# A transformer block on eight cores: TensorE dummies in the first pauses, and the first stage in another order

## Chip, cores and metric

One Trainium2 chip, eight cores, each with its own share of the batch. The time is that of the device, in microseconds (us), and it is that of the slowest of the eight cores.

## What is computed

One block with two parts. The first is cross-attention: the layernorm of x (batch 32, 64 channels, 256 positions) gives the queries, a second input c gives keys and values; eight heads of eight channels, rotary embedding on queries and keys, softmax over 256 positions. The second is a mixture of experts: eight gated experts with 176 hidden units, of which the best two by a router's score are weighted by a softmax.

```
x = x + tanh(g_xattn) * (Wo softmax(rope(Wq ln(x) + bq) rope(Wk c + bk) / sqrt(8)) (Wv c + bv) + bo)
y = ln(x);  w = softmax over the top 2 of (y Wg)
x = x + tanh(g_ffn) * sum over e of w[e] * (silu(y W1[e]) * (y W2[e])) W3[e]
```

## The kernel before

Each core has four batch elements, as two pairs (p = 0, 1); a pair fills the 128 partitions with 2 x 64 channels. The order of the work is written out by hand, engine by engine, with semaphores between the engines; each engine runs its own list in order.

**Loads.** SP (SyncE) issues, one behind the other on one queue: `xc` of pair 0 (x and c, L226), `wp` (five projection matrices, for k, k swapped, q, q swapped and v, L227), `tab` (rope tables, biases, the identity, the output projection, L228), `xc` of pair 1 (L229), and then four pieces of the experts' weights.

**First stage.** TensorE begins with seven matmuls of zeros into a PSUM bank that nobody reads (`warm`, L272; WARM_START, L196). Then it projects k of pair 0 (two matmuls, each shown as two rows of the profile, L277), q of pair 0 (waits for `x_normed[0]`), k of pair 1 (waits for its `xc`) and v (L290). VectorE (DVE) takes the layernorm's statistics (L694, L698), fills `kM`'s buffer 1 with zeros (L856), normalises x (`norm_x`, L702), waits for `tab` and does the rope on k and then q of pair 0 (L709, L714), with the rounding rest `lo` of q (L718). ScalarE (ACT) rounds k and q to their high part (`kq_hi`, L633, L637); GpSimd (POOL) gives k's rest (L997). GpSimd also gives the layernorm's inverse root (L942, L944), clears `vE`, the tile of v (L991, 128x2048), and later does the norm and the rope of pair 1.

**Attention.** The heads are worked on in eight groups (n = 0 to 7) of four heads. A group needs: `stack_k`, `stack_q` (selection matmuls, L309, L319), copies by ScalarE and, through SP's queue, small DMAs that place k's heads in a masked tile `kM` (`mask_k`, L244; group 0 is masked by ScalarE and VectorE instead); four `score` steps (L334), whose row maxima VectorE takes (`row_max`, L747); `add_max` (L344), which puts the maxima beside q; ScalarE's copy `copy_qm` (L573); four transposed score steps `score_t` (L358) with ScalarE's exponentials (L579); and `weigh` (L372), the product with v. Rows of ones in `kM`'s three buffers are written by ScalarE (`ones`, L612). A small product with bv (L459) stands on TensorE between `stack_q(0)` and `stack_k(1)`.

**Second part.** For each pair: residual, layernorm (GpSimd's inverse root again), a turn of x by TensorE (`turn_x2`, L386), the up-projections (L394), the turn of h (L431) and the down-projection (L441). GpSimd splits all expert weights into a high and a low part as they come in (L970 to L983); of the down weights it rounds the first piece (L979) ahead of the second layernorm's inverse root.

Of the kernel before, what the change touches and what calls it, by code (L numbers as in the profile page):

```python
# [21 lines left out]
ALU = mybir.AluOpType  # L22
# [8 lines left out]
P = 128  # L31
PAIRS = B // 2
GH = 4
# [26 lines left out]
A_ALL = A_GATES + 2  # L60
# [25 lines left out]
def build(nc, xc_in, w_proj, table, w_up, w_down, out):  # L86
    xc_d = xc_in.rearrange("(n b) c t -> n (b c) t", b=2)
    o_d = out.rearrange("(n b) c t -> n (b c) t", b=2)
    with ExitStack() as stack:
# [12 lines left out]
        wp = sb("wp", [P, 5, P])  # L102
# [4 lines left out]
        wo, gts = tab[:, A_WO:A_WO + C + 1], tab[:, A_GATES:A_GATES + 2]  # L107
# [88 lines left out]
        WARM_START = 7  # L196
# [28 lines left out]
        def _(sp):  # L225
# [10 lines left out]
            def mask_k(n):  # L236

                sp.wait_ge(q_copied, n + 1)
                if n < KBUF:
                    sp.wait_ge(k_ones, GH * (n + 1))  # L240
# [27 lines left out]
        def _(pe):  # L268
# [19 lines left out]
            def project_v(p):  # L288
                for s in range(TC):
                    mm = pe.matmul(pv_bank[:, p * T + s * P:p * T + (s + 1) * P], ct[:, p, s * P:(s + 1) * P], wp[:, 4, :],  # L290
                                   start=True, stop=True)
                mm.then_inc(v_proj, 1)
# [156 lines left out]
            project_k(0, st_bank[0])  # L449
            for r in range(2):  # L450
                project_q(0, st_bank[1], r)
            project_k(1, aux)
            project_v(0)
            stack_k(0)
            project_v(1)
            stack_q(0)
            pe.wait_ge(rope[0], 5)
# [3 lines left out]
            stack_k(1)  # L461
            stack_q(1)
            score(0, 0)
            score(0, 1)
# [36 lines left out]
            weigh(last - 2)  # L501
            score_t(last - 1, 3)
            add_max(last)
            score_t(last, 0)
            score_t(last, 1)
            turn_x2(0)
# [37 lines left out]
        def _(act):  # L544
# [81 lines left out]
            ones(1, (k_zeroed, 2), 0)  # L626
            ones(1, (k_zeroed, 2), 1)
# [3 lines left out]
            nc.scalar.activation(tg[:], gts[:], ACT.Tanh).then_inc(tanh_g, 1)  # L631
            act.wait_ge(rope[0], ROPE_K)
            nc.scalar.activation(kq_hi[:, 0, 0, :], rot_a[:, 0, 0, :], ACT.Identity).then_inc(k_hi0, 1)  # L633
            ones(1, (k_zeroed, 2), 2)
            ones(1, (k_zeroed, 2), 3)
# [4 lines left out]
            copy_q(0)  # L640
            copy_kq(1)
            copy_rope(0)
            for j in range(GH):
                ones(2, (k_zeroed2, 1), j)
# [18 lines left out]
            expo(last - 1, 2)  # L663
            expo(last - 1, 3)
            copy_qm(last)
# [25 lines left out]
        def _(dve):  # L691
# [13 lines left out]
            def rotate():  # L705
# [21 lines left out]
                nc.vector.tensor_copy(ident_r[:], ident).then_inc(ident_ready, 1)  # L727
                lo(1)

# [74 lines left out]
            def route(p):  # L804

                col = [rt[:, i, p:p + 1] for i in range(6)]
                dve.wait_ge(dexp_done, p + 1)
# [280 lines left out]
```

## Time and profile before

| | |
|---|---|
| median of 3 runs | 84.45 us (84.26 to 84.67) |
| the profiled execution's own time | 84.17 us |
| its span, on the slowest core (core 6) | 82.4 us |
| spans of the eight cores | 80.4 to 82.4 us |
| busy on core 6 | PE 89%, DVE 71%, ACT 52%, POOL 57% of the span |
| chain that ended last | PE 69%, DVE 15%, issue 5%, DMA 4%, ACT 3% |

The span goes from the first to the last instruction of a core; the 1.77 us between 82.4 and 84.17 lie around it. A row of the timeline reads: start, length, engine, line, operation, output <- input, shapes, how many instructions are merged; in brackets how long the engine stood idle before it, and what ended that.

### The profile page before, as it was taken

The numbers are of one execution on the slowest core, as the hardware profiler recorded it, in microseconds if no ns is written. First come the engines' busy times: TensorE is split into PE (matmuls) and PEld (weight loads), VectorE is DVE, ScalarE is ACT, GpSimd is POOL, SyncE is SP. The second block draws the span as 40 slices with busy tenths as digits, with TensorE's granted clock in tenths as the row PEclk, the third lists the DMA queues.
The fourth block names the chain that finished last, engine by engine and source line by source line (L and its number), as shares of the span: only waits on it lengthen the run. The fifth ranks groups of instructions, "written<-read, shape, count | busy, mean of one in ns | idle before, by whom it ended". The sixth has DMA issues, their size and how long they took to land.

```text
span 82.4 us, 1633 instructions; the slowest of 8 cores (80.4 to 82.4 us)
## 1 busy us (share of the span) xinstructions
PE 73.3 (89%) x535; PEld 59.7 (72%) x535; DVE 58.4 (71%) x141; ACT 43.2 (52%) x92; POOL 47.1 (57%) x56
## 2 busy tenths in 40 slices
PE   4966999697699999999899969999989999999970
PEld 1243789586596968695667546967969999999950
DVE  5389576678676849993988863779997888388520
ACT  6818524787887787778646654551134222134200
POOL 7658301899999999999997626006689900000000
PEclk9999999999999999999999999999999999999999
DMA  0989970000101526175016940000000000001001
GB/s 5 271 198 278 278 264 3 0 24 24 36 12 44 141 90 173 61 201 200 18 28 192 330 186 4 8 0 0 0 0 0 8 0 0 0 0 64 0 0 64
DMA packets 3607, 6.60 MB, mean 80 GB/s; under 512 B 624, under 2 KB 1552, under 8 KB 3600
## 3 DMA queue, kind: packets, MB, share of 16 engines
q1 hardware_dynamic: 3600, 6.51, 26.4%
q8 instruction: 4, 0.07, 0.3%
q14 instruction: 3, 0.02, 0.1%
HBM read 5.55 MB, written 0.26 MB: 71 GB/s over the span
## 4 chain that ended last, share of the span: by engine, by line
PE 69%; DVE 15%; issue 5%; DMA 4%; ACT 3%; DVEq 0%; ACTq 0%
PE pv_bank L372 10%; PE s_bank L334 9%; PE st_bank L358 9%; PE s_bank L394 7%; PE stk_bank L394 6%; PE pv_bank L441 5%; PE aux L441 5%; DMA xc<-in_xc_dram 4%; PE st_bank L277 4%; PE st_bank L431 2%; DVE mpl L747 2%; DVE xn L702 2%; DVE h L836 2%; PE aux L277 2%; PE pv_bank L290 2%
## 5 line engine op out<-in xcount | busy, mean ns | idle before, releaser
L747 DVE TENSOR_REDUCE mpl<-s_bank 128x2 fp32r<-128x512 f32 x32 | 20.7, 682 | 7.2 <-PE s_bank L334 7.0
L579 ACT ACTIVATE probs<-st_bank 128x512 f32<-128x512 f32 x32 | 18.5, 598 | 8.3 <-PE st_bank L358 7.6
L334 PE MATMUL s_bank<-kM,kqS 128*128 128x256 f32 x64 | 13.6, 297 | 1.4 <-DVE mpl L747 1.3
L358 PE MATMUL st_bank<-qM,kM 128*128 128x256 f32 x64 | 13.2, 290 | 1.4 <-ACT qM L573 1.3
L974 POOL TENSOR_TENSOR wup_lo<-w_raw,wup_hi 128x704 fp32r<-128x704 f32 (+1 forms) x8 | 13.7, 1712 | 0.7
L358 PEld LDWEIGHTS st_bank<-qM,kM 128*128 128x128 f32 x64 | 9.8, 189 | 2.7 <-ACT qM L573 1.7
L334 PEld LDWEIGHTS s_bank<-kM,kqS 128*128 128x128 f32 x64 | 9.6, 189 | 2.5 <-issue 2.3
L372 PE MATMUL pv_bank<-probs,vE 128*32 128x256 f32 x128 | 8.6, 385 | 0.0
L983 POOL TENSOR_TENSOR wdn_lo<-w_raw,wdn_hi 128x704 fp32r<-128x704 f32 x4 | 6.8, 1701 | 1.7 <-DVE oT L763 1.5
L604 ACT ACTIVATE hT_hi<-st_bank 128x512 fp32r<-128x512 f32 (+1 forms) x6 | 3.4, 562 | 7.0 <-PE st_bank L431 6.9
L979 POOL TENSOR_SCALAR wdn_hi<-w_raw 128x704 fp32r<-128x704 f32 x4 | 3.1, 779 | 6.6 <-DVE oT L763 5.5
L970 POOL TENSOR_SCALAR wup_hi<-w_raw 128x704 fp32r<-128x704 f32 (+1 forms) x8 | 6.3, 790 | 0.0
L612 ACT ACTIVATE kM<-kM 32x256 fp32r<-32x256 f32 x12 | 5.0, 413 | 2.2 <-DVE kM L856 2.0
L372 PEld LDWEIGHTS pv_bank<-probs,vE 128*32 128x32 f32 x128 | 3.3, 109 | 2.6 <-ACT probs L579 0.2
L597 ACT ACTIVATE rot_a<-s_bank 128x352 f32<-128x352 f32 x4 | 1.8, 462 | 5.5 <-PE s_bank L394 5.5
L844 DVE TENSOR_TENSOR hT_lo<-st_bank,hT_hi 128x512 fp32r<-128x512 f32 (+1 forms) x6 | 3.8, 639 | 1.2 <-ACT hT_hi L604 1.2
L942 POOL TENSOR_SCALAR veps<-mv 128x1 f32<-128x1 f32 x4 | 0.9, 224 | 6.3 <-DVE mv L698 5.4
L272 PE MATMUL s_bank<-zeros_b 128*128 128x512 bf16 x7 | 3.2, 631 | 1.2 <-DVE zeros_b L851 1.2
L394 PE MATMUL s_bank<-wup_hi,xT_hi 128*128 128x352 f32 (+1 forms) x16 | 4.2, 342 | 0.0
L394 PE MATMUL stk_bank<-wup_hi,xT_hi 128*128 128x352 f32 x16 | 4.1, 339 | 0.0
L394 PE MATMUL s_bank<-wup_hi,xT_lo 128*128 128x352 f32 (+1 forms) x16 | 3.9, 324 | 0.0
L394 PE MATMUL s_bank<-wup_lo,xT_hi 128*128 128x352 f32 (+1 forms) x16 | 3.9, 324 | 0.0
(141 smaller groups left out, 174.7 us busy)
## 6 DMA issues: line engine op xcount, KB each, us to landing
w_raw<-in_w_up_dram SPq DMA_DIRECT2D x6, 352.0 KB, 3.5
w_raw<-in_w_down_dram SPq DMA_DIRECT2D x4, 352.0 KB, 4.3
w_raw<-in_w_up_dram SPq DMA_DIRECT2D x2, 356.0 KB, 7.4
kM<-kqS SPq DMA_DIRECT2D x28, 24.0 KB
xc<-in_xc_dram SPq DMA_DIRECT2D x2, 256.0 KB, 4.9
tab<-in_table_dram SPq DMA_DIRECT2D x1, 360.0 KB, 5.3
wp<-in_w_proj_dram SPq DMA_DIRECT2D x1, 320.0 KB, 3.9
out_dram<-res SPq DMA_DIRECT2D x2, 128.0 KB, 1.7
```

The lines of the kernel that those rows point to most:

```text
L277: pe.matmul(to[:, r * T:(r + 1) * T], wp[:, 2 * i + r, :], src, start=True, stop=True).then_inc(done, 1)
L334: mm = pe.matmul(s_bank[h % 2][:, t * T:(t + 1) * T], kqS[:, n % 2, 0, t * P:(t + 1) * P], kM[:, n % KBUF, h, :], start=True, stop=True)
L358: mm = pe.matmul(st_bank[h % 2][:, s * T:(s + 1) * T], kM[:, n % KBUF, h, s * P:(s + 1) * P], qM[:, n % 2, :], start=True, stop=True)
L372: mm = pe.matmul(pv_bank[Q * j:Q * j + Q, 0:T], vE[:, p, s, e, b * GH + j, :], probs[:, n % 2, j, s, :], start=(e == 0 and s == 0), stop=( ...
L394: mm = pe.matmul(to, a[i](k), b[j](k), start=(first and n == 0 and k == 0), stop=(last and n == 2 and k == KD - 1))
L441: mm = pe.matmul(y_bank[p][:, 0:T], a[:, j % HBUF, i * P:(i + 1) * P], w[:, b0 + i, :], start=(b0 + i == 0 and m == 0), stop=(b0 + i == FC ...
L579: nc.scalar.activation(probs[:, n % 2, h, :, :].rearrange("p s t -> p (s t)"), st_bank[h % 2][:], ACT.Exp, scale=SCALE).then_inc(exp_done, 1)
L612: nc.scalar.activation(kM[rows, buf, j, :], kM[rows, buf, (j + 1) % GH, :].bitcast(F32), ACT.Identity, bias=1.0).then_inc(k_ones, 1)
L747: nc.vector.tensor_reduce(mpl[:, n % 2, :, Q * h + MROW:Q * h + MROW + 1].rearrange("p t o -> p (t o)"), s_bank[h % 2][:].rearrange("p (t ...
L970: nc.gpsimd.tensor_scalar(up_piece(wup_hi, i), load_raw(i), 1.0, 0.0, ALU.mult, ALU.add).then_inc(up_rounded, 1)
L974: nc.gpsimd.tensor_tensor(up_piece(wup_lo, i), load_raw(i), up_piece(wup_hi, i).bitcast(F32), ALU.subtract).then_inc(up_split, 1)
L983: nc.gpsimd.tensor_tensor(dn_piece(wdn_lo, i), load_raw(UP_LOADS + i), dn_piece(wdn_hi, i).bitcast(F32), ALU.subtract).then_inc(dn_split, 1)
```

## The change

- TensorE: nine zero matmuls at the start, and one each in three later places (behind k of pair 0, behind v of pair 0, ahead of `stack_q(0)`). The product with bv moves behind `score(0, 1)`.
- The matrix of v comes with `tab`; `wp` has four matrices. `project_v` waits for `tab`.
- GpSimd waits for the norm of x of pair 0 before it clears `vE`.
- ScalarE writes all ones of buffer 2 early, those of buffer 1 in between, and takes over a small scaling (`tgh`).
- VectorE takes pair 1's statistics inside the rope of pair 0, and copies the identity later; a small operation with bv moves behind the fourth row maximum.
- In the last group `add_max` and `copy_qm` come one step earlier, and `turn_x2(0)` stands ahead of `score_t(last, 1)`.

```diff
-        wp = sb("wp", [P, 5, P])
+        wp = sb("wp", [P, 4, P])
-        wo, gts = tab[:, A_WO:A_WO + C + 1], tab[:, A_GATES:A_GATES + 2]
+        wo, gts, wv = tab[:, A_WO:A_WO + C + 1], tab[:, A_GATES:A_GATES + 2], tab[:, A_WV:A_WV + P]
-        WARM_START = 7
+        WARM_START, WARM_X, WARM_K, WARM_Q = 9, 1, 1, 1
@@ SyncE, mask_k @@
                 if n < KBUF:
-                    sp.wait_ge(k_ones, GH * (n + 1))
+                    sp.wait_ge(k_ones, GH * KBUF)
             def project_v(p):
+                pe.wait_ge(tab_in, 16)
@@ TensorE, the order @@
             project_k(0, st_bank[0])
+            warm(WARM_X)
             for r in range(2):
                 project_q(0, st_bank[1], r)
             project_k(1, aux)
             project_v(0)
+            warm(WARM_K)
             stack_k(0)
             project_v(1)
+            warm(WARM_Q)
             stack_q(0)
+            stack_k(1)
+            stack_q(1)
+            score(0, 0)
+            score(0, 1)
             pe.wait_ge(rope[0], 5)
             for b in range(2):
                 mm = pe.matmul(st_bank[1][b * C:(b + 1) * C, 0:1], wo[:, 0:C], wo[:, C:C + 1], start=True, stop=True)
             mm.then_inc(bv_projected, 1)
-            stack_k(1)
-            stack_q(1)
-            score(0, 0)
-            score(0, 1)
             score(0, 2)
...
             weigh(last - 2)
+            add_max(last)
             score_t(last - 1, 3)
-            add_max(last)
             score_t(last, 0)
+            turn_x2(0)
             score_t(last, 1)
-            turn_x2(0)
             weigh(last - 1)
@@ ScalarE @@
             for j in range(GH):
                 ones(0, (k_zeroed, 1), j)
-            ones(1, (k_zeroed, 2), 0)
-            ones(1, (k_zeroed, 2), 1)
+            for j in range(GH):
+                ones(2, (k_zeroed2, 1), j)
             select(0, slice(0, 3, 2))
             select(1, slice(0, 4, 3))
             select(2, slice(1, 3))
             nc.scalar.activation(tg[:], gts[:], ACT.Tanh).then_inc(tanh_g, 1)
+            ones(1, (k_zeroed, 2), 0)
             act.wait_ge(rope[0], ROPE_K)
             nc.scalar.activation(kq_hi[:, 0, 0, :], rot_a[:, 0, 0, :], ACT.Identity).then_inc(k_hi0, 1)
+            ones(1, (k_zeroed, 2), 1)
             ones(1, (k_zeroed, 2), 2)
-            ones(1, (k_zeroed, 2), 3)
+            act.wait_ge(tanh_g, 1)
+            nc.scalar.activation(tgh[:], tg[:, 1:2], ACT.Identity, scale=0.5).then_inc(tanh_g, 1)
             act.wait_ge(rope[0], ROPE_Q)
             nc.scalar.activation(kq_hi[:, 0, 1, :], rot_a[:, 0, 1, :], ACT.Identity).then_inc(q_hi0, 1)
             mask_k(0, 0)
             mask_k(0, 1)
             copy_q(0)
+            ones(1, (k_zeroed, 2), 3)
             copy_kq(1)
             copy_rope(0)
-            for j in range(GH):
-                ones(2, (k_zeroed2, 1), j)
             copy_rope(1)
...
             expo(last - 1, 2)
+            copy_qm(last)
             expo(last - 1, 3)
-            copy_qm(last)
             expo(last, 0)
@@ VectorE, in rotate() @@
                 add(1, 5)
-                nc.vector.tensor_copy(ident_r[:], ident).then_inc(ident_ready, 1)
+                norm_stats(1)
                 lo(1)
+                norm_moments(1)
...
             rotate()
             mask_k(0, 2)
-            norm_stats(1)
-            norm_moments(1)
             mask_k(0, 3)
+            nc.vector.tensor_copy(ident_r[:], ident).then_inc(ident_ready, 1)
             dve.wait_ge(mpl_zeroed, 1)
             row_max(0, 0)
             row_max(0, 1)
+            row_max(0, 2)
+            row_max(0, 3)
             dve.wait_ge(tanh_g, 1)
             dve.wait_ge(bv_projected, 1)
-            nc.vector.tensor_scalar(tgo[:], st_bank[1][:, 0:1], bias[4], tg[:, 0:1], ALU.add, ALU.mult)
-            nc.vector.tensor_scalar(tgh[:], tg[:, 1:2], 0.5, None, ALU.mult).then_inc(gates_ready, 1)
-            row_max(0, 2)
-            row_max(0, 3)
+            nc.vector.tensor_scalar(tgo[:], st_bank[1][:, 0:1], bias[4], tg[:, 0:1], ALU.add, ALU.mult).then_inc(gates_ready, 1)
@@ GpSimd @@
             inverse_root(0, ln1, root1, mv, veps, rstd)
+            pool.wait_ge(x_normed[0], 1)
             nc.gpsimd.memset(vE[:], 0.0).then_inc(v_ones, 1)
```

## Rows read from the trace of the kernel before

**Rows 1.** All cores: span and mean granted TensorE clock.
```profile
core 2: 81.4 us, clock 1.000
core 3: 81.2 us, clock 1.000
core 4: 81.9 us, clock 0.979
core 5: 81.6 us, clock 0.979
core 6: 82.4 us, clock 0.998
core 7: 80.4 us, clock 0.998
```

**Rows 2.** Timeline of core 6, TensorE, 0 to 20 us.
```profile
1.18 3.17 PE L272 MATMUL s_bank<-zeros_b 128*128 128x512 bf16 x7 [1.18 <-DVE zeros_b L851]
5.10 2.08 PE L277 MATMUL st_bank<-xc,wp 128*128 128x256 f32 x4 [0.75 <-DMA wp<-in_w_proj_dram]
7.87 2.07 PE L277 MATMUL st_bank<-xn,wp 128*128 128x256 f32 x4 [0.69 <-DVE xn L702]
...
14.82 0.64 PE L334 MATMUL s_bank<-kM,kqS 128*128 128x256 f32 x4
```

**Rows 3.** Timeline of core 2, TensorE, 0 to 20 us.
```profile
5.17 1.13 PE L277 MATMUL st_bank<-xc,wp 128*128 128x256 f32 x4 [0.82 <-DMA wp<-in_w_proj_dram]
7.02 1.13 PE L277 MATMUL st_bank<-xn,wp 128*128 128x256 f32 x4 [0.72 <-DVE xn L702]
8.54 1.13 PE L277 MATMUL aux<-xc,wp 128*128 128x256 f32 x4 [0.39 <-DMA xc<-in_xc_dram]
9.51 0.61 PE L290 MATMUL pv_bank<-wp,xc 128*128 128x128 f32 x4
...
11.88 0.28 PE L459 MATMUL st_bank<-tab 128*64 128x1 f32 x4
...
12.67 0.63 PE L334 MATMUL s_bank<-kM,kqS 128*128 128x256 f32 x4
```

**Rows 4.** Timeline of core 4, TensorE: the projection of q.
```profile
7.72 1.59 PE L277 MATMUL st_bank<-xn,wp 128*128 128x256 f32 x4 [1.83 <-DVE xn L702]
```

**Rows 5.** Timeline of core 3, TensorE: the projection of k.
```profile
6.17 1.13 PE L277 MATMUL st_bank<-xc,wp 128*128 128x256 f32 x4 [1.83 <-DMA wp<-in_w_proj_dram]
```

**Rows 6.** Timeline of core 6, all engines: norm of x, vE's clearing, second norm.
```profile
5.87 1.80 POOL L991 MEMSET vE<- 128x2048 f32 x1
5.96 1.86 DVE L702 TENSOR_SCALAR xn<-xc,mv,rstd 128x256 f32<-128x256 f32 x1
...
47.70 0.41 DVE L783 TENSOR_SCALAR xn<-x,mv,rstd 128x256 f32<-128x256 f32 x1 [0.71 <-POOL rstd L944]
```

**Rows 7.** Timeline of core 2, VectorE, rope of pair 0.
```profile
7.73 0.48 DVE L709 SCALAR_TENSOR_TENSOR rot_a<-st_bank,tab 128x256 f32<-128x256 f32 x1 [0.77 <-DMA tab<-in_table_dram]
...
11.09 0.43 DVE L718 TENSOR_TENSOR kq_lo<-rot_a,kq_hi 128x256 fp32r<-128x256 f32 x1 [0.35 <-ACT kq_hi L637]
```

**Rows 8.** Timeline of core 2, GpSimd: rest of k.
```profile
9.60 0.73 POOL L997 TENSOR_TENSOR kq_lo<-rot_a,kq_hi 128x256 fp32r<-128x256 f32 x1 [2.49 <-ACT kq_hi L633]
```

**Rows 9.** The page's costliest groups: ones of kM.
```profile
L612 ACT ACTIVATE kM<-kM 32x256 fp32r<-32x256 f32 x12 | 5.0, 413 | 2.2 <-DVE kM L856 2.0
```

**Rows 10.** Waits of core 2, 17 to 47 us (total, times, longest).
```profile
PE stk_bank L309 <- POOL kq_lo L962: 0.2, 1, 0.2
```

**Rows 11.** Timeline of core 2, last group, 43 to 51 us.
```profile
45.59 0.78 POOL L979 TENSOR_SCALAR wdn_hi<-w_raw 128x704 fp32r<-128x704 f32 x1 [2.33 <-DMA w_raw<-in_w_down_dram]
...
47.36 0.41 DVE L783 TENSOR_SCALAR xn<-x,mv,rstd 128x256 f32<-128x256 f32 x1 [1.37 <-POOL rstd L944]
...
47.54 0.74 PE L358 MATMUL st_bank<-qM,kM 128*128 128x256 f32 x4 [0.79 <-ACT qM L573]
```

**Rows 12.** Timeline of core 6, TensorE, last group.
```profile
48.54 0.74 PE L358 MATMUL st_bank<-qM,kM 128*128 128x256 f32 x4 [0.79 <-ACT qM L573]
```

More of the change, by code:

```diff
@@ L59 @@
 A_GATES = A_WO + C + 1
-A_ALL = A_GATES + 2
+A_WV = A_GATES + 2
+A_ALL = A_WV + P
 LOAD = 2 * CW
@@ L288, in project_v @@
             def project_v(p):
+                pe.wait_ge(tab_in, 16)
                 for s in range(TC):
-                    mm = pe.matmul(pv_bank[:, p * T + s * P:p * T + (s + 1) * P], ct[:, p, s * P:(s + 1) * P], wp[:, 4, :],
+                    mm = pe.matmul(pv_bank[:, p * T + s * P:p * T + (s + 1) * P], ct[:, p, s * P:(s + 1) * P], wv,
                                    start=True, stop=True)
@@ L807, in route @@
                 dve.wait_ge(dexp_done, p + 1)
+                dve.wait_ge(tanh_g, 2)
                 nc.vector.tensor_scalar(col[2], col[1], 1.0, None, ALU.add).then_inc(gate[p], 1)
@@ L1054 @@
     iota = _np.broadcast_to(_np.arange(E, dtype=_np.float32)[None, :], (P, E))
-    table = _np.concatenate([rope_tables(), biases, _np.eye(P, dtype=_np.float32), iota, w_o, gates], axis=1)
+    table = _np.concatenate([rope_tables(), biases, _np.eye(P, dtype=_np.float32), iota, w_o, gates, w_proj[:, 4]], axis=1)
+    w_proj = w_proj[:, 0:4]
     ups = [a["L0_ffn_W" + n].reshape(E * HID, KD, P) for n in "12"]
```

## The prediction

> **What bounds the kernel now.** The page comes first: TensorE (PE) is busy 89% of the span, and most of the chain that ended last is PE. That says where the time lies, not what can go. So I read the spans of the cores next, because the slowest core is the time: 80.4 us to 82.4 us [rows 1]. All cores run the same program; core 6 loses 2.0 us to core 7 somewhere.
>
> TensorE's timeline shows where. On core 6 the four rows of k's projection take 2.08 us and those of q 2.07 us [rows 2]; on core 2 the same rows take 1.13 us each [rows 3]. That is the lower of TensorE's two clock levels (1.2 GHz) against the higher (2.4 GHz). Core 6 reaches the first `score` at 14.82 us [rows 2], core 2 at 12.67 us [rows 3]: 2.15 us lost in one stage. Core 4 is between: it fell back after standing idle for 1.83 us, and q's rows took 1.59 us [rows 4]. So now the slowest core is one whose TensorE stayed at 1.2 GHz in the first stage, and the idle times there (0.75 and 0.69 us on core 6 [rows 2]) are what the dummies would fill.
>
> From the first `score` to the end of the span core 6 needs 82.4 - 14.82 = 67.6 us, core 2 81.4 - 12.67 = 68.7 us [rows 1 to 3]. The second is longer, so a core that starts sooner does not keep all of it.
>
> Then I asked what bounds the first stage where the clock is high already. VectorE's rope on core 2 waits for `tab` until 7.73 us, and from there to the rest of q at 11.09 us it runs nearly without a stop [rows 7]; k of pair 1 waits for its own load until 8.54 us [rows 3]. Loads set this stage, and the change moves 64 KB from `wp` into `tab`, so that the bytes ahead of `tab`'s end stay the same.
>
> **The change, part by part.** The sum is made against the profiled execution: span 82.4 us, time 84.17 us, 1.77 us around the span. The median of the runs shown, 84.45 us, is 0.28 us above.
>
> *Dummies and clock.* Seven dummies take 3.17 us [rows 2], so 0.45 us each at 1.2 GHz and, by the ratio of 1.13 to 2.08, about 0.23 us at the higher level. Nine reach to about 5.2 us, when core 6's weights land (5.10 us [rows 2]); with the one behind k, TensorE has no idle time from 1.2 us until q is ready. I expect the high level on all cores by the time q is projected. Core 6 then reaches `score` at about core 2's 12.67 us: between 0 (nothing changes) and 2.15 us, taken 2.15. Its span would be about that of core 2, 81.4 us, which is then the slowest. This term is 82.4 - 81.4 = 1.0 us. The load of `wp` gets a fifth smaller; I take nothing for that. Where the weights land before the dummies end, up to two dummies (0.9 us) delay k; the wait for `tab` hides it, without that cover it would count.
>
> *The norm of x.* It took 1.86 us beside GpSimd's clearing of `vE` (5.87 to 7.67 us), while the same operation later takes 0.41 us [rows 6]. So 1.45 us shorter, or nothing if the 1.86 us are its own. On core 2 q's projection waited 0.72 us for it [rows 3], but its rope can't start before `tab`: 0 for the end. `vE` is then cleared about 0.5 us later; GpSimd stood idle 2.49 us before its next step, k's rest [rows 8], which covers that. If that cover were gone, `stack_k(0)` would be late by as much.
>
> *Order of the first stage, on core 2's path.* The bv product leaves: 0 to 0.28 us gained [rows 3]. The dummies behind v and ahead of `stack_q(0)` stand there instead: 0 to 2 x 0.23 us lost; k's rest and q's rest are awaited anyway, so mostly hidden. ScalarE has ones (0.41 us each [rows 9]) ahead of k's and q's rounding: 0 to 0.2 us lost each way, as the rope takes as long. VectorE's statistics of pair 1 fill the 0.35 us in which it waits for ScalarE [rows 7], where the identity's copy stood too; queued behind them is q's rest. Between -0.28 and +0.6 us; taken -0.1, near the row of bv, because the waits cover the rest. Priced at nothing: `project_v`'s wait for `tab` (7.73 us [rows 7] against v at 9.51 us [rows 3]; 1.8 us of cover, behind it the whole PE list); SP's wait for all ones (the last stands on ScalarE ahead of the copy for which SP waits anyway); the small bv operation behind the row maxima; `tgh` on ScalarE; ones of buffer 2 early (ScalarE waits for `tab` then).
>
> *GpSimd's chain.* Pair 1's statistics come earlier, so its norm and rope end earlier; on core 2 `stack_k(4)` waited 0.2 us for that rope [rows 10]. Between 0 and 0.2 us; taken -0.2, since the norm comes about 1 us sooner.
>
> *Last group.* `score_t(7, 0)` stood idle 0.79 us for `copy_qm` [rows 11, 12]; `add_max` one step earlier takes up to 0.7 us of it away. But `turn_x2(0)`, now ahead of `score_t(7, 1)`, needs the second norm. On core 6 that ended at 48.11 us, 0.43 us before `score_t(7, 0)` [rows 6, 12]; on core 2 at 47.77 us, 0.23 us after it, because GpSimd waited 2.33 us for the down weights [rows 11]. So core 6 would gain 0.6 us, core 2 next to nothing. 0 to 0.6 us; taken -0.2, nearer to core 2, as that is the kind of core that ends last.
>
> *Sum.* -1.0 - 0.1 - 0.2 - 0.2 = -1.5 us. 84.17 - 1.5 = 82.67 us; I say 82.7 us, and don't add the 0.28 us of the median, as runs differ most by which cores start at the low clock.
>
> The Trainium skill ("TensorE: Matmul & The Clock Gate", Part 1) says that for modelling the ramp of the clock costs under 1% of a typical kernel's span. Here rows 2 and 3 show 2.15 us, 2.6% of 82.4; by the page at most 0.8 us would be there to gain.
>
> **The rivals.**
> 1. *A core stays at 1.2 GHz all the same.* On core 3 the weights landed only at 6.17 us, after 1.83 us of idling [rows 5]; nine dummies leave about 1 us of that. Against: core 3 was at the high level there. Such a core would be like core 4, 81.9 us [rows 1], less the 0.5 us of the other terms: 81.4 + 1.77 = 83.2 us, up to 83.7 us with the median's 0.28 and no gain in the last group.
> 2. *The ramp is worth less.* The first stage of the slow cores is set by loads and VectorE, not by the clock; of 2.15 us only 0.8 us comes off core 6, and nothing else moves: 84.45 - 0.8 = 83.65 us. For it: the later stretch of core 2 is 1.1 us longer than core 6's. This is also the outcome if the skill's rule above holds.
> 3. *Slower: the dummies only cost.* If idling is not what kept core 6 low, it stays at 1.2 GHz until the first `score`, and three dummies of 0.45 us stand on its path: +1.35 us, less 0.28 us for bv: 84.17 + 1.05 = 85.2 us. It decides once one core in eight is still low at 11 us. Against: core 4 fell just after its idle time [rows 4], and core 6 rose after a stretch without any.
> 4. *The last group and the first stage give all.* The slowest is like core 3 (81.2 us [rows 1]), with 0.28 + 0.2 + 0.6 us off: 80.1 + 1.77 = 81.9 us.
>
> That the norm is no faster at all is no rival in time: `tab` hides it.
>
> **How the numbers follow.** Forecast 0.60, rival 1 0.17, rival 2 0.08, rival 3 0.06, rival 4 0.09. Only rival 3 is slower, and only a tail of rivals 1 and 2 lies within 0.5% of 84.45 us (0.42 us, about what a measurement of this kernel can tell from no change): 0.07. So faster 0.87, same 0.07, slower 0.06. The range: down to rival 4 with a little more, 81.7 us; up over rivals 1 and 2 to 83.8 us; left out are rival 3 and the tails.
>
> **What would show it.** Right: on all cores q's four rows take about 1.1 us; the norm of x takes about 0.4 us, `vE`'s clearing begins after it; the first rope operation still waits for `tab` at about 7.7 us; the first `score` comes at 12.3 to 12.7 us on all cores; spans differ by under 1 us. `turn_x2(0)` waits for the second norm on cores whose down weights land late. Wrong: a core with 2 us for q's rows; the rope waiting for GpSimd or ScalarE; `stack_k(0)` waiting behind a dummy for more than 0.25 us; an idle time of 0.8 us still ahead of `score_t(7, 0)`.

## The result, and the profile after

| | before | changed |
|---|---|---|
| median of 14 runs each | 84.45 us | 83.9 us |
| ratio, 95% interval | | 0.9941 (0.9914 to 0.9969) |
| profiled execution: time, slowest span | 84.17, 82.4 us | 83.76, 81.9 us |

The ratios, here and below, leave disturbed runs out; the medians don't. The change saves about 0.5 us where the sum had 1.5 us. The first view is that of all cores, as in [rows 1]: span and mean granted clock.

```profile
core 0: 79.8 us, clock 1.000
core 1: 81.9 us, clock 1.000
core 2: 78.8 us, clock 1.000
core 3: 80.6 us, clock 0.997
core 4: 79.2 us, clock 1.000
core 5: 81.5 us, clock 1.000
core 6: 80.6 us, clock 1.000
core 7: 80.4 us, clock 0.999
```

Six cores end by 80.6 us, where one did before (cores 0 and 1, not among [rows 1], took 81.3 and 81.1 us), yet the slowest ends only 0.5 us earlier: the cores stand 3.1 us apart, where they stood 2.0 us apart. So the question is what holds core 1 (and 5) back. Core 1's TensorE in the first stage, the rows that answer to [rows 2, 3]:

```profile
1.18 4.02 PE L273 MATMUL s_bank<-zeros_b 128*128 128x512 bf16 x9 [1.18 <-DVE zeros_b L860]
4.99 1.23 PE L278 MATMUL st_bank<-xc,wp 128*128 128x256 f32 x4
...
6.66 1.13 PE L278 MATMUL st_bank<-xn,wp 128*128 128x256 f32 x4 [0.22 <-DVE xn L709]
9.31 1.13 PE L278 MATMUL aux<-xc,wp 128*128 128x256 f32 x4 [1.52 <-DMA xc<-in_xc_dram]
...
12.91 0.71 PE L336 MATMUL s_bank<-kM,kqS 128*128 128x256 f32 x4
```

Core 1's VectorE and then its GpSimd (compare [rows 6, 7]):

```profile
6.20 0.41 DVE L709 TENSOR_SCALAR xn<-xc,mv,rstd 128x256 f32<-128x256 f32 x1
8.12 0.48 DVE L716 SCALAR_TENSOR_TENSOR rot_a<-st_bank,tab 128x256 f32<-128x256 f32 x1 [1.51 <-DMA tab<-in_table_dram]
```

```profile
6.67 1.80 POOL L999 MEMSET vE<- 128x2048 f32 x1 [0.51 <-DVE xn L709]
```

What the change set out to do, it does: q's four rows take 1.13 us (1.03 to 1.13 on all cores), the norm 0.41 us, and the clearing comes behind it. But the rope waits for `tab` until 8.12 us, and k of pair 1 stands 1.52 us for its `xc`. All eight cores, read from the same rows ("middle" is from the first `score` to the start of `score_t(7, 0)`, "end" from there to the end of the span, all in us):

| core | rope starts | first score | middle | end | wait for kM |
|---|---|---|---|---|---|
| 0 | 7.97 | 12.77 | 33.27 | 33.76 | 0 |
| 1 | 8.12 | 12.91 | 35.16 | 33.83 | 1.0 |
| 2 | 6.87 | 11.66 | 33.31 | 33.83 | 0 |
| 3 | 7.61 | 12.39 | 33.94 | 34.27 | 0.5 |
| 4 | 7.38 | 12.16 | 33.24 | 33.80 | 0 |
| 5 | 8.42 | 13.21 | 34.14 | 34.15 | 0.7 |
| 6 | 7.56 | 12.53 | 33.83 | 34.24 | 0.4 |
| 7 | 7.32 | 12.11 | 33.90 | 34.39 | 0.5 |

Three things show. The first score follows the rope by 4.8 us on seven cores (5.0 on core 6), and on all eight the rope waits for `tab`: `tab`'s landing sets it. The middle is 33.3 us where nothing waits for kM, and up to 1.9 us longer where something does: cores 0 and 1 begin within 0.14 us of each other and end 2.1 us apart. The wait costs more than its own 1.0 us, because VectorE's work falls behind too: one group later core 1's TensorE stands 0.60 us for `att`, the attention output from VectorE (L775 below), which core 0's doesn't, and the chain that ended last goes on through VectorE to that row. And the end is up to 0.6 us longer on cores 3, 5, 6 and 7. TensorE of core 1, groups 6 and 7 (the waits in brackets):

```profile
38.11 0.50 PE L336 MATMUL s_bank<-kM,kqS 128*128 128x256 f32 x2 [1.04 <-DMA kM<-kqS]
...
43.86 0.65 PE L382 MATMUL aux<-att,tab 128*64 128x256 f32 x4 [0.60 <-DVE att L775]
...
48.07 0.50 PE L360 MATMUL st_bank<-qM,kM 128*128 128x256 f32 x2 [0.18 <-ACT qM L578]
48.41 0.38 PE L388 MATMUL aux<-tab,xn 128*128 128x128 f32 x2
```

SP's queue of the same core (issue time, not transfer time):

```profile
32.60 1.02 SPq L235 DMA_DIRECT2D w_raw<-in_w_up_dram  x2
33.72 8.20 SPq L245 DMA_DIRECT2D kM<-kqS  x8
```

and what the DMA engines moved, by stretches of 1 us (the last two columns), on core 0 and then on core 1:

```profile
34.00:35.00 1.00, 1.00 (x8) 0.87 (x7) 0.94 (x3) 0.48 (x1) 1.00 (x1) 1.00 1.00 327
35.00:36.00 1.00, 1.00 (x16) 0.69 (x19) 1.00 (x2) 0.98 (x3) 1.00 (x2) 1.00 0.92 344
```

```profile
34.00:35.00 1.00, 1.00 (x10) 0.88 (x8) 0.94 (x3) 0.66 (x2) 1.00 (x1) 1.00 0.81 172
35.00:36.00 1.00, 1.00 (x14) 0.78 (x16) 1.00 (x2) 0.82 (x2) 1.00 (x2) 1.00 0.85 242
36.00:37.00 1.00, 1.00 (x18) 0.43 (x7) 0.20 (x1) 0.75 (x2) 0.92 (x2) 1.00 0.85 323
```

SP issues two pieces of up weights (352 KB each) and behind them the small copies of group 6 (24 KB each). They land behind the 704 KB: on core 0 at 327 to 344 GB/s just in time, on core 1 a microsecond later. The chain that ended last names the same piece, `DMA kM<-kqS` from 33.72 us for 4.34 us, and ahead of it GpSimd's splitting of weights, for which SP waits before it may issue the second piece. The kernel before had this wait too, of 0.5 to 0.6 us on six cores and 0.2 us on core 7; core 6 had none. Its middle was 34.4 to 34.9 us on the seven and 33.7 us on core 6. In the waits of core 2, 17 to 47 us, stood a line that the prediction did not read:

```profile
PE s_bank L334 <- DMA kM<-kqS: 0.6, 1, 0.6
```

### The profile page after: what moved, and what is told of

The parts are those of the page before. It is cut to its first block, busy times and chain, and to the rows that moved or that the text cites. A ratio compares the mean times of both kernels' runs of the same rounds, so it can differ in the third digit from the quotient of the medians.

```text
span 81.9 us, 1645 instructions; the slowest of 8 cores (78.8 to 81.9 us)
## 1 busy us (share of the span) xinstructions
PE 71.8 (88%) x540; PEld 57.8 (71%) x540; DVE 58.6 (72%) x140; ACT 43.5 (53%) x93; POOL 47.1 (58%) x56
## 4 chain that ended last, share of the span: by engine, by line
PE 39%; POOL 21%; DMA 14%; DVE 13%; issue 4%; ACT 3%; SPq 2%; DVEq 0%; POOLq 0%
DMA xc<-in_xc_dram 9%; POOL wup_lo L981 8%; PE s_bank L396 7%; PE stk_bank L396 6%; DMA kM<-kqS 5%; PE pv_bank L443 5%; PE aux L443 5%; PE pv_bank L374 4%; POOL wup_hi L977 4%; PE st_bank L360 3%; DVE oT L771 2%; PE st_bank L433 2%; DVE h L845 2%; DVE mpl L755 2%; POOL rot_a L965 2%
## 5 line engine op out<-in xcount | busy, mean ns | idle before, releaser
L755 DVE TENSOR_REDUCE mpl<-s_bank 128x2 fp32r<-128x512 f32 x32 | 20.7, 681 | 7.3 <-PE s_bank L336 7.0
L360 PE MATMUL st_bank<-qM,kM 128*128 128x256 f32 x64 | 13.3, 290 | 0.8 <-ACT qM L578 0.7
L273 PE MATMUL s_bank<-zeros_b 128*128 128x512 bf16 x12 | 5.2, 568 | 1.2 <-DVE zeros_b L860 1.2
L396 PE MATMUL stk_bank<-wup_lo,xT_hi 128*128 128x352 f32 x16 | 3.9, 324 | 0.0
```

What stands on the lines that cost most here:

```text
L273: pe.matmul(to[:], zeros_b[:, 0:P], zeros_b[:], start=True, stop=True)
L360: mm = pe.matmul(st_bank[h % 2][:, s * T:(s + 1) * T], kM[:, n % KBUF, h, s * P:(s + 1) * P], qM[:, n % 2, :], start=True, stop=True)
L396: mm = pe.matmul(to, a[i](k), b[j](k), start=(first and n == 0 and k == 0), stop=(last and n == 2 and k == KD - 1))
L755: nc.vector.tensor_reduce(mpl[:, n % 2, :, Q * h + MROW:Q * h + MROW + 1].rearrange("p t o -> p (t o)"), s_bank[h % 2][:].rearrange("p (t ...
```

## The experiments

Theory A: the clock is no longer what counts; the slowest core is made by `tab`'s landing, by small copies that stand behind large loads in SP's queue, and by the second norm. Rivals: the dummies themselves cost (B), `tab` with v's matrix lands later (C), a wait removed comes back at the next one (D). All medians stand against the kernel before on the same chip (84.41 to 84.52 us in the four series). The last two columns are spans: the slowest core, and the mean of the eight, each averaged over the runs that the ratio uses.

| kernel | median us | ratio (95%) | slowest | mean core |
|---|---|---|---|---|
| before | 84.4 to 84.5 | 1 | 82.3 to 82.6 | 81.4 to 81.6 |
| changed (c1) | 83.90 | 0.9934 (0.9900 to 0.9969) | 82.0 | 80.6 |
| a1 | 84.03 | 0.9935 (0.9895 to 0.9975) | 82.1 | 81.2 |
| a2 | 83.58 | 0.9891 (0.9856 to 0.9927) | 81.7 | 80.5 |
| a3 | 83.49 | 0.9882 (0.9836 to 0.9928) | 81.5 | 80.7 |
| a4 | 83.59 | 0.9847 (0.9786 to 0.9907) | 81.4 | 80.4 |
| c2 | 83.19 | 0.9864 (0.9808 to 0.9920) | 81.4 | 80.5 |
| c3 | 84.13 | 0.9886 (0.9814 to 0.9957) | 81.8 | 80.6 |
| c4 | 82.79 | 0.9808 (0.9755 to 0.9861) | 81.0 | 80.1 |
| d1 | 81.69 | 0.9695 (0.9635 to 0.9755) | 79.8 | 79.3 |
| d2 | 81.51 | 0.9695 (0.9635 to 0.9754) | 79.7 | 79.2 |
| d3 | 83.73 | 0.9940 (0.9903 to 0.9977) | 81.7 | 80.5 |
| d4 | 83.84 | 0.9945 (0.9895 to 0.9994) | 81.8 | 80.8 |
| e1 | 82.56 | 0.9797 (0.9743 to 0.9851) | 80.7 | 79.9 |
| e2 | 83.82 | 0.9922 (0.9886 to 0.9958) | 82.0 | 81.1 |
| e3 | 81.62 | 0.9675 (0.9625 to 0.9726) | 79.7 | 79.3 |

### What the clock and the norm are worth

**a1, the dummies alone** in the kernel before:

```diff
-        WARM_START = 7
+        WARM_START, WARM_X, WARM_K, WARM_Q = 9, 1, 1, 1
             project_k(0, st_bank[0])
+            warm(WARM_X)
...
+            warm(WARM_K)
             stack_k(0)
...
+            warm(WARM_Q)
             stack_q(0)
```

> The kernel before with nothing but the dummies (nine, and one each in three places). Theory A (the dummies put every core at the high clock in the first stage; what is left is set by the landing of tab and, on some cores, by a wait of score for kM's small DMAs behind the up weights): q's four rows about 1.1 us on all cores, no core's first score later than 13.3 us, the wait for kM 0.5 to 1.0 us on some cores, ratio 0.990 to 0.998. Rival B (the two dummies on the path cost what the clock gives back): ratio 1.000 or more, first score later than 13.3 us.

0.9935: as much as the whole change, 0.55 us by the ratio. On the mean core it is 0.4 us against the whole change's 1.0 us. The first scores came at 12.1 to 13.0 us on seven cores; on core 7, where `wp` landed 1.01 us after the nine dummies, q's rows still took 1.91 us and the score came at 13.86 us.

**a2, all but the dummies:**

```diff
-        WARM_START, WARM_X, WARM_K, WARM_Q = 9, 1, 1, 1
+        WARM_START, WARM_X, WARM_K, WARM_Q = 7, 0, 0, 0
```

> The changed kernel with seven dummies at the start and none later. Theory A: at least one core at the low clock in q's rows (about 2 us), first score there 13 to 14.5 us, ratio 0.994 to 1.000, so the dummies are worth 0 to 0.6%. Rival B: faster than the changed kernel, ratio 0.990 or less, because nothing stands ahead of the stacks.

0.9891: no slower without them. That is below theory A's range and within rival B's (0.990 or less), but the interval overlaps those of the changed kernel, and two later pairs of runs with and without dummies (c2 and c3, d2 and e3) differ by 0.2%, once each way: no cost of the dummies is shown. The first scores of 13 us and more that theory A expected are missing but one (13.04 us). Cores 0, 1 and 2 were at the lower level for q or for k of pair 1 (1.57 to 2.08 us), and the first score came 4.8, 5.3 and 5.4 us behind the rope: at most 0.6 us late. Core 1 of a2, TensorE:

```profile
4.86 2.08 PE L278 MATMUL st_bank<-xc,wp 128*128 128x256 f32 x4 [0.52 <-DMA wp<-in_w_proj_dram]
6.73 1.91 PE L278 MATMUL st_bank<-xn,wp 128*128 128x256 f32 x4
8.51 2.08 PE L278 MATMUL aux<-xc,wp 128*128 128x256 f32 x4
10.38 0.73 PE L292 MATMUL pv_bank<-tab,xc 128*128 128x128 f32 x4
...
12.71 0.71 PE L336 MATMUL s_bank<-kM,kqS 128*128 128x256 f32 x4 [0.21 <-ACT kqS L559]
```

Core 4 of e2 (below), which has neither the dummies nor the quick norm, has the same slow rows:

```profile
4.73 2.08 PE L277 MATMUL st_bank<-xc,wp 128*128 128x256 f32 x4 [0.38 <-DMA wp<-in_w_proj_dram]
7.66 2.08 PE L277 MATMUL st_bank<-xn,wp 128*128 128x256 f32 x4 [0.85 <-DVE xn L702]
9.52 1.91 PE L277 MATMUL aux<-xc,wp 128*128 128x256 f32 x4
11.23 1.06 PE L290 MATMUL pv_bank<-wp,xc 128*128 128x128 f32 x4
...
12.52 1.05 PE L290 MATMUL pv_bank<-wp,xc 128*128 128x128 f32 x4
...
14.71 0.65 PE L334 MATMUL s_bank<-kM,kqS 128*128 128x256 f32 x4
```

The rows of k and q are as slow, the score 2.0 us earlier. What differs is how long the low level lasts. On a2's core q follows k without a pause, and by v's rows the level is high again (0.73 us, then 0.60 us; 0.61 us is usual). On e2's core q starts after a pause of 0.85 us for the norm, v's rows still take 1.06 and 1.05 us, and the score comes 7.0 us behind the rope (7.66 us). Other cores agree. Core 0 of the kernel before had the slow norm and 2.07 and 2.08 us for k and q, but no pause ahead of q; v took 0.61 us, and the score came 5.2 us behind the rope. Core 6 of before [rows 2] paused 0.69 us, had 1.06 and 1.05 us for v, and its score came 7.1 us behind. Where only the first v was still slow (1.02 us on core 4 of before, 0.71 us on core 7 of e2), it came 5.9 us behind. So half speed through k and q alone makes a score up to 0.6 us late, and 2 us are lost where it lasts through both of v's rows. The slow norm matters here as one maker of pauses; c1 (below) has such a core with the quick norm. Why one core stays low behind a pause and another rises is not shown.

**d3, the changed kernel with `vE` cleared at once:**

```diff
             inverse_root(0, ln1, root1, mv, veps, rstd)
-            pool.wait_ge(x_normed[0], 1)
             nc.gpsimd.memset(vE[:], 0.0).then_inc(v_ones, 1)
```

> The changed kernel with GpSimd clearing vE at once, as before the change. All theories: the norm of x takes 1.86 us again beside the clearing, q's projection starts 1.2 to 1.5 us later. Theory A (tab and xc set the first score): first score at rope + 4.8 us as with the wait, the time within 0.2 us of the changed kernel (ratio 0.993), and the pause ahead of k of pair 1 shorter by 1.2 us. Rival G (the norm is part of what the change gains): 0.3 to 0.6 us slower than the changed kernel, ratio 0.998 to 1.0.

0.9940, the changed kernel's ratio. The norm takes 1.86 us on all cores, where it took 0.41 us in the changed kernel, so it is the clearing beside it that makes it slow. Core 6's VectorE,

```profile
5.42 1.86 DVE L709 TENSOR_SCALAR xn<-xc,mv,rstd 128x256 f32<-128x256 f32 x1
```

its GpSimd

```profile
5.33 1.80 POOL L998 MEMSET vE<- 128x2048 f32 x1
```

and its TensorE:

```profile
7.34 1.13 PE L278 MATMUL st_bank<-xn,wp 128*128 128x256 f32 x4 [1.40 <-DVE xn L709]
8.87 1.13 PE L278 MATMUL aux<-xc,wp 128*128 128x256 f32 x4 [0.40 <-DMA xc<-in_xc_dram]
```

TensorE waits 1.40 us for the norm and 0.40 us for `xc`, where core 1 of the changed kernel waited 0.22 and 1.52 us: the pause moves from behind k to behind q. First scores follow the rope by 4.8 us as before the edit. The mean core stands at 80.5 to 80.6 us with the dummies, with the quick norm (a2) or with both, so neither adds anything to the other. The changed kernel with neither was not run, so what the two are worth together there is not shown. On the 1.86 us, the Trainium skill ("SBUF — State Buffer", SBUF: two separate sides) says that GpSimd and VectorE share one pair of ports, taken as an exclusive lock for a whole instruction; the trace agrees: the norm ends at 7.28 us, just behind the 1.80 us clearing that began at 5.33 us.

**c1, the changed kernel again:**

> The changed kernel itself once more, beside its three variants. All theories: 83.9 us, ratio to the kernel before 0.994; one core or two in eight wait 0.7 to 1.0 us for kM's small DMAs in group 6 (from first score to score_t(7,0) 35 us there, 33.3 us on the others), several wait 0.2 to 0.6 us for the second norm.

83.90 us. The profiled execution had a core that fell back to 1.2 GHz, as in rival 1 of the prediction: core 3, 82.4 us, granted clock 0.979. Its TensorE:

```profile
5.96 1.03 PE L278 MATMUL st_bank<-xn,wp 128*128 128x256 f32 x4
9.87 1.13 PE L278 MATMUL aux<-xc,wp 128*128 128x256 f32 x4 [2.88 <-DMA xc<-in_xc_dram]
10.83 0.91 PE L292 MATMUL pv_bank<-tab,xc 128*128 128x128 f32 x4
...
14.87 0.71 PE L336 MATMUL s_bank<-kM,kqS 128*128 128x256 f32 x4
```

After 2.88 us without work it fell back (v's rows behind it took 0.91 to 1.05 us instead of 0.61), and the score came 7.2 us after the rope instead of 4.8. That pause, ahead of k of pair 1, has no dummies, and by d3's rows the quick norm has made it longer.

**d2, three dummies there** (on top of d1, below):

```diff
                 project_q(0, st_bank[1], r)
+            warm(3)
             project_k(1, aux)
```

> The same with three more dummies, between the projection of q and that of k of pair 1, where TensorE stood idle up to 2.9 us for that pair's xc; on the two cores of the earlier runs where it stood longest (2.88 and 2.26 us) it fell back to the lower level and the first score came at 14.9 and 14.0 us. Theory F (that pause is what is left of the clock's loss): no core with first score over 13.2 us, the median as without them or up to 0.2 us less, and the runs above the median fewer. Theory B (dummies cost on the path): first score up to 0.4 us later on cores whose xc comes early, 0.1 to 0.3 us slower.

No first score after 12.51 us, and 81.51 us against d1's 81.69: within the intervals. No cost is seen, and no gain can be told from none.

**e3, all edits without dummies**, the last test of them:

```diff
-        WARM_START, WARM_X, WARM_K, WARM_Q = 9, 1, 1, 1
+        WARM_START, WARM_X, WARM_K, WARM_Q = 7, 0, 0, 0
-            warm(3)
```

> The kernel with all edits (two tables, root first, loads between) without any dummies but the seven of before. Theory A: first score at rope + 4.8 us on the cores whose clock holds; those that fall back behind a long pause (one or two in eight) come 1 to 2 us later, and with no later wait to level them the slowest core shows it: 0.5 to 1 us slower than with all dummies (81.5 us), ratio 0.972 to 0.98. Theory J (dummies are worth nothing): 81.5 to 81.7 us, ratio 0.9695.

81.62 us, 0.9675 against 0.9695 with them. Theory A's own expectation (0.5 to 1 us slower) missed, theory J's came: seven cores show 1.4 to 2.1 us for k and two 1.39 and 1.67 us for q, yet every first score comes 4.8 us after the rope. With `xc` landing early (no pause ahead of k of pair 1 is over 1.50 us), the dummies are worth nothing that can be measured.

### What the small copies wait for

**a3, masks of group 6 ahead of both loads** in the changed kernel:

```diff
             mask_k(5)
+            mask_k(6)
             load_up(RAW + 2)
             load_up(RAW + 3)
-            mask_k(6)
             mask_k(7)
```

> The changed kernel with SP's order changed alone: the small DMAs of group 6 are issued ahead of the last two loads of up weights. Theory A (these loads hold back kM's DMAs, and the slowest core is the one where this costs most): no core waits for kM by over 0.2 us, from the first score to score_t of the last group 33.3 us on all cores (it was 35.2 us on the slowest), ratio 0.980 to 0.988. Rival D (the wait moves on: group 7's DMAs or GpSimd's splitting come late in its place): a wait of the same size elsewhere, ratio 0.992 to 0.997.

83.49 us, 0.4 us less, but the intervals overlap (0.9882 against 0.9934 or 0.9941), so a gain in time is not shown. The rows do show a shift: the middle fell to 33.3 to 33.9 us on all cores (35.2 on the worst in the changed kernel), but the end rose to 34.1 to 34.6: the second norm comes later now, and `turn_x2(0)` waits for it. Rival D is partly right, and waits for kM of 0.2 to 0.5 us are back on five cores, in group 7.

**c2, GpSimd's second root ahead of rounding down weights**, on top of a3:

```diff
+            inverse_root(0, ln2, root2, mv2, veps2, rstd2)
             round_down(0)
-            inverse_root(0, ln2, root2, mv2, veps2, rstd2)
```

> SP issues the masks of group 6 ahead of the last two pieces of up weights, and GpSimd takes the second layernorm's inverse root ahead of rounding the first piece of down weights. Theory A (both waits lie on the path and are only there by the order of two queues): no wait over 0.5 us for kM, none over 0.2 us for the second norm in turn_x2(0); 33.3 to 33.9 us from the first score to score_t(7,0) on all cores and 33.8 us from there to the end; about 82.6 us, ratio 0.978. Theory D (a wait removed comes back at the next one): 83.5 us as with the masks alone (ratio 0.988), with the time in a later wait, for down weights or for the up weights that are now late.

83.19 us where 82.6 was expected: a miss. The wait for kM had moved to group 7 (0.4 to 1.0 us on six cores), and `turn_x2(0)` still waited 0.2 to 0.7 us on most: on core 7 GpSimd stood 2.05 us for the up weights, which are loaded later, and came to the root only when they were split. **c3** is c2 with seven dummies only:

> The same without the dummies that the change adds (seven at the start, as before). Theory A (with the quick norm the first stage is set by tab's landing, at either clock): within 0.3 us of the run with them, although some cores show 1.6 to 2.1 us for the rows of q; first score at rope + 4.8 us on all cores. Theory of the prediction (the clock is worth 1 us): 0.8 to 1.0 us slower than the run with them, a core with first score at 14 us or later.

Inconclusive by the ratios. Its core 5 stood 2.26 us ahead of k of pair 1, fell back, and was the slowest (82.3 us): its first score at 14.04 us is what the theory of the prediction expected without dummies, but c1's core 3 did the same with them. Seven cores show rope + 4.8 us, core 4 among them with 2.07, 1.91 and 1.62 us for k, q and k of pair 1.

**c4, `tab` in two DMAs** on top of c2, with the rope's tables first and v's and the output's matrices behind `xc` of pair 1:

```diff
-            sp.dma_start(tab[:], table).then_inc(tab_in, 16)
+            sp.dma_start(tab[:, 0:A_IOTA], table[:, 0:A_IOTA]).then_inc(tab_in, 16)
             sp.dma_start(xc[:, 1].rearrange("p i t -> p (i t)"), xc_d[1]).then_inc(x_in[1], 16)
+            sp.dma_start(tab[:, A_IOTA:A_ALL], table[:, A_IOTA:A_ALL]).then_inc(tab2_in, 16)
```

> The masks and the root first, with dummies, and tab in two DMAs: what the rope needs first, then xc of pair 1, then the output projection and v. Theory A (tab's landing sets the first score): rope starts 0.3 us earlier in the mean of the cores (7.65 us in the changed kernel), the first score with it, 0.2 to 0.3 us less in all. Rival E (the landing of the whole stream sets it, as v and k of pair 1 are needed for the first scores too): rope earlier, first score not, same time within 0.2 us.

The rope starts at 7.23 us in the mean of the cores (7.63 in c1), the first score at 12.0 us, on all cores 4.8 us behind it. In the rows theory A holds and E does not; in time the intervals of c4 and c2 overlap. But the middle now takes 34.1 to 34.6 us on five cores. Core 2's queue of SP, then its TensorE:

```profile
35.58 1.38 SPq L236 DMA_DIRECT2D w_raw<-in_w_up_dram  x2
37.06 3.04 SPq L246 DMA_DIRECT2D kM<-kqS  x4
```

```profile
41.39 0.51 PE L337 MATMUL s_bank<-kM,kqS 128*128 128x256 f32 x2 [1.19 <-DMA kM<-kqS]
```

The same pattern one group later: both loads now stand ahead of group 7. Is it SP that issues the copies late, or do the bytes ahead of them land late? By issue time two loads would just fit: four copies take 3.0 us (0.76 us each), a load 0.5 us, and a group 4.1 us (from one group's copies to the next in e1's rows below). In e1 the copies of group 6 are issued 20.7 us after the first score on core 6 (33.96 and 13.25 us), no earlier than on core 1 of the changed kernel (33.72 and 12.91 us: 20.8 us), and nothing waits for them there. So in group 6 it is the second 352 KB ahead of the copies that makes them late. In c4 the copies of group 7 are also issued 0.4 us later than in e1 (25.2 us after the first score, 37.06 and 11.86 us, against 24.8 us), so a part of its 1.19 us can be SP's.

**d1, one load ahead of each group**, on top of c4:

```diff
             mask_k(5)
-            mask_k(6)
             load_up(RAW + 2)
+            mask_k(6)
             load_up(RAW + 3)
             mask_k(7)
```

> As the kernel with two tables, but the last two pieces of up weights stand one ahead of the masks of group 6 and one ahead of those of group 7, so that no group's masks stand behind both. There the masks of group 7 were issued from 37.06 us, behind both loads, 1.9 us after the copy that they need, and score(7,0) waited 1.2 us on the worst core. Theory A (the queue's order alone makes that wait): no wait for kM over 0.5 us on any core, from the first score to score_t(7,0) 33.3 to 33.9 us, 0.2 to 0.5 us less than with both ahead of group 7 (82.8 us, ratio 0.981, in another series): ratio 0.976. Theory D (the wait moves on to the next group or to the second norm): no change, ratio 0.981, with waits of 0.5 to 1 us for the second norm or the up weights.

81.69 us, more of a gain than expected (a ratio of 0.9695 against 0.976). The middle takes 33.2 to 33.3 us and the end 33.8 to 34.1 on all cores, and nothing waits for kM any more. What is left between the cores (78.4 to 80.4 us) is the first score, 11.3 to 13.3 us.

**e1 and e2, the same order of the queue alone**, in the changed kernel and in the kernel before:

> The changed kernel with one edit: the last two pieces of up weights one ahead of the masks of group 6, one ahead of those of group 7. Theory A: no wait for kM over 0.3 us on any core, 33.2 to 33.5 us from the first score to score_t(7,0) on all (33.2 to 35.2 before the edit); 33.8 to 34.5 us from there on, as the second norm is waited for on some; first score as in the changed kernel, 11.7 to 13.2 us: slowest 13.1 + 33.3 + 34.1 = 80.5 us, 82.4 us in time, ratio 0.977. Rival D: over 83.2 us.

> The kernel before with that one edit and nothing of the change. Theory A: the wait for kM (0.5 to 0.6 us on most cores) goes, but score_t(7,0) waits 0.8 us for copy_qm in its place: 33.7 us from the first score to there on all cores (33.7 to 34.9 before), then 33.8; first scores 12.2 to 14.8 us as before, so 81.3 to 82.3 us of span, 83.2 to 84.0 us in time, ratio 0.985 to 0.995. Then the change is worth about 1 us once the queue is in order. Rival I (the change added the wait, nothing to gain without it): ratio 1.0.

In e1 SP's queue on core 6 reads

```profile
32.86 0.52 SPq L235 DMA_DIRECT2D w_raw<-in_w_up_dram  x1
33.96 3.03 SPq L245 DMA_DIRECT2D kM<-kqS  x4
37.03 0.51 SPq L235 DMA_DIRECT2D w_raw<-in_w_up_dram  x1
38.07 3.02 SPq L245 DMA_DIRECT2D kM<-kqS  x4
```

and no core waits for kM; the middle is 33.2 to 33.3 us, and the time falls by 1.3 us against c1, to 82.56 us. In e2 it falls by 0.7 us, to 83.82 us. Both came as theory A said (82.4; 83.2 to 84.0), but e2's middle is 33.5 to 34.6 us, not 33.7. So the wait was there before the change; it costs the changed kernel more; and with it gone the change is worth 83.82 - 82.56 = 1.26 us by the medians (1.06 us by the ratios, which are good to 0.3 and 0.5 us). e1 still has the second norm late on two cores; core 4's GpSimd and TensorE:

```profile
44.41 0.78 POOL L986 TENSOR_SCALAR wdn_hi<-w_raw 128x704 fp32r<-128x704 f32 x1 [1.65 <-DMA w_raw<-in_w_down_dram]
45.27 0.23 POOL L949 TENSOR_SCALAR veps<-mv 128x1 f32<-128x1 f32 x1
```

```profile
46.66 0.44 PE L388 MATMUL aux<-tab,xn 128*128 128x128 f32 x2 [0.55 <-DVE xn L791]
```

The Trainium skill ("DMA: Bandwidth & Descriptors", Queues, rings and completion order) says that descriptors of one ring are consumed in ring order; a3, c4, d1 and e1 agree, as the wait stays with whichever group stands behind both loads.

### The other parts

**a4, v's matrix back in `wp`** (the projections' tile has five matrices again, and v doesn't wait for `tab`):

> The changed kernel with v's matrix back in wp, tab as before. Rival C (the longer tab lands later and delays the rope on all cores): the rope starts 0.2 to 0.4 us earlier, ratio 0.990 to 0.992. Theory A (the bytes ahead of tab's end are the same): rope starts at 6.9 to 8.2 us as before, ratio 0.993 to 0.996, as the changed kernel.

The rope starts at 7.1 to 8.4 us, so `tab` lands no earlier without v's 64 KB, and rival C's reason falls. The ratio, 0.9847, is below what either theory said. Its interval overlaps that of c1 a little and the first measurement's not at all, so moving v may have cost some time; what would cause that was not tried.

**d4, the last group as before** in the changed kernel:

```diff
             weigh(last - 2)
-            add_max(last)
             score_t(last - 1, 3)
+            add_max(last)
             score_t(last, 0)
-            turn_x2(0)
             score_t(last, 1)
+            turn_x2(0)
```

> The changed kernel with the last group's order as before: add_max and copy_qm one step later, turn_x2(0) behind score_t(7,1). The prediction gave this part 0.2 us. Theory A: score_t(7,0) waits 0.8 us for copy_qm again, where no kM wait came before it 0.4 us more from the first score to there, but 33.8 us on all cores from there to the end (34.2 to 34.4 on some with the change): 0 to 0.2 us slower than the changed kernel on the slowest core. Rival H: turn_x2 ahead of score_t(7,1) costs more than the order gives: 0.2 us faster.

83.84 us: no difference in time. Without the new order the middle is 34.0 to 34.7 us and the end 33.7 to 33.9; with it, the middle is 0.7 us shorter where kM does not wait (33.3 us) and the end up to 0.6 us longer where the second norm is late. The mean core gains about 0.2 us (80.78 against c1's 80.58, in another series), the slowest nothing.

## Why the prediction missed

**The step that failed** is the end of the clock's term: "Its span would be about that of core 2, 81.4 us, which is then the slowest", hence 1.0 us. This term measured by itself (a1, the dummies alone) is 0.55 us. The step took one core of one execution for the slowest of eight in all. The mean core did lose 1.0 us (81.54 to 80.58 us over the runs of c1's series), but the slowest lost 0.6 (82.63 to 82.02). Two things stand in the place of the clock. `tab` lands anywhere from 6.9 to 8.4 us, so the last of eight first scores comes at 13.2 us (12.9 us in c1, but for the core that fell back), not at 12.7 as on core 2. And on two or three cores of the changed kernel's two profiled executions the masks of group 6 land 0.7 to 1.0 us late. That second one stood in the trace of before, 0.6 us on core 2 itself; the prediction noted that core 2's later stretch was 1.1 us longer than core 6's and did not look for the reason: core 6 is the one core without that wait. e1 and e2 show its size: without it the change is worth 1.1 to 1.3 us, near the 1.5 of the sum. That runs differ most by which cores start at the low clock, the prediction's reason for leaving out the 0.28 us of the median, is shown by no run, as rows are known of the profiled executions alone.

**Clock and dummies.** What the prediction said of core 6 holds: low through v's rows, it lost 2.15 us in the first stage. Wrong is what the dummies are worth over all cores. In the profiled execution q takes 1.03 to 1.13 us everywhere; yet with dummies a1's core 7 and d1's core 0, whose weights landed 1.01 and 0.51 us behind them, still took 1.91 us, and c1's core 3 fell back in a pause that has none. Without dummies half speed through k and q cost nothing (e3) to 0.6 us (a2). The Trainium skill's rule that the ramp costs under 1% of a typical kernel's span ("TensorE: Matmul & The Clock Gate", Part 1), which the prediction set against its 2.6%, agrees better with the time: the dummies alone gave 0.65% (0.25 to 1.05%). With the quick norm they gave nothing that shows (a2, e3).

**Signs.** q's rows, the norm (0.41 us) and the clearing behind it came as forecast, and ahead of `score_t(7, 0)` 0.18 us are left of 0.79. Two signs failed: the first scores lie at 11.7 to 13.2 us, not at 12.3 to 12.7, and the spans differ by 3.1 us, not by under 1.

**The norm of x**, costed at 0 for the end: right where the dummies are in place (d3); without them it was not taken back. Clearing `vE` later cost nothing either: on core 1 GpSimd still stood idle 1.24 us before k's rest. **Order of the first stage**, -0.1: right; from the rope to the first score 4.94 us on core 2 before [rows 3, 7], 4.8 us after. **GpSimd's chain**, -0.2: no matmul of `stack_k(4)` stands idle for GpSimd any more (on core 4 a weight load still waits 0.2 us); what this part gave was not measured alone. **Last group**, -0.2: the size holds for the mean core (d4), and the place where it is given back is the one named, `turn_x2(0)` behind the second norm.

**The rivals.** Rival 1 happens, in two places. Where it was put, behind a late `wp`, it shows on a1's core 7 and d1's core 0 (first scores at 13.86 and 13.30 us). In the changed kernel itself it shows in the pause ahead of k of pair 1 (c1's core 3; by the granted clock in 2 of c1's 12 runs), and there it costs more than the 83.2 to 83.7 us given (84.25 and 84.47 us). Rival 2's 83.65 us lies near the measured time, as does the upper end of rival 1, and rival 2 has half of the reason, that loads and VectorE set the first stage; that nothing else moves is wrong. Rival 3 falls in time, as no cost of the dummies shows, though its sign, a core still low at 11 us, came on c1's core 3. Rival 4's 81.9 us is reached only by d1 and what stands on it. That the change came out faster, as forecast, is clear of the noise (0.9914 to 0.9969), but it owes that only in part to the step given for it. The measured 83.9 us lies 0.1 us above the range, whose upper end held rival 2 but not a second wait beside it.

**What stays open:** why `tab` lands 1.5 us later on some cores than on others in one execution, and whether neighbours share the rate; why a core falls back behind a pause on some occasions and not on others (2.22 us on core 5 of the changed kernel did nothing). The best version, with the queue in order, the root first and `tab` in two, needs 81.5 to 81.7 us, 3% below the kernel before, with the dummies or without.

## What to carry to other kernels

When the time is that of the slowest of several cores, a term taken from the slowest core is worth no more than the step down to the next, and the next must be read from all cores with its own waits, the small ones too: here a wait of 0.5 to 0.6 us that six of eight cores had. Of a core with slow rows ask how long they last and what waits for them: the same slow rows of k and q cost 0.2 us on one core and 2 us on another. Look at what stands ahead of small copies in their queue: here one 352 KB load ahead of each group's copies cost no wait, two did on five of eight cores. Move a load by one group and look where the wait goes.

## What was unexpected in the hardware

**The granted clock did not show the slow start.** Core 6 of before needed 2.08 and 2.07 us for k and q [rows 2], twice core 2's 1.13, and the stretch of 5 us in which they lie (PE, PEld, DVE, ACT, POOL busy, granted clock, DMA share, GB/s) reads

```profile
5.00:10.00 5.00, 4.20 (x9) 2.94 (x10) 4.00 (x6) 2.82 (x9) 3.20 (x6) 1.00 0.98 275
```

Core 1 of a2 has 1.000 over its span with the same slow rows. The column showed falls later on (0.979 on c1's core 3), not a low level held from the start; there only the rows' lengths tell.

**A load's rate differs from core to core by nearly two at the same point of the program:** 327 against 172 GB/s on cores 0 and 1 from 34 to 35 us (each counted from its own start), for the same two pieces. That they share something is only argued.
